# Sums of eight targets' rows kept in four PSUM banks during the matrix fill

## What was changed

Visits are still taken in turns of four. A product is now added up in PSUM: its bank is the window's number modulo four, read into registers of TensorE, and ScalarE copies a bank out when the window's last visit is done and writes zeros into it for its next window. One store goes out per window (392 in all). The one-hots of a turn are made for two visits by VectorE alone, and for the other two by both engines, GpSimd making the 128x196 one with the weight. Two turns' one-hots have room at a time. The diff, cut to its core (in the second part the lines taken out are left out, since the kernel above shows them):

```diff
@@ -139,12 +140,13 @@ allocate
-    m.v_key, m.v_hi, m.v_w, m.win_no = (m.big[:, at + n * VISITS:at + (n + 1) * VISITS] for n in range(4))
+    m.v_key, m.win_no = (m.big[:, at + n * VISITS:at + (n + 1) * VISITS] for n in (0, 1))
+    m.v_hw = m.big[:, at + 2 * VISITS:at + 4 * VISITS].rearrange("p (v n) -> p v n", n=2)
...
+    m.v_win = m.gx_all[0:1, VISITS:2 * VISITS].bitcast(I32)
+    m.win_end = m.gx_all[0:1, 0:NWIN].bitcast(I32)
@@ dense_plan
+            nc.vector.memset(win_last[:, NWIN - 1:NWIN], float(VISITS))
+            nc.vector.scalar_tensor_tensor(out=win_last[:, 0:NWIN - 1], in0=win_at[0:1, 1:NWIN], scalar=1.0 / WIN,
+                                           in1=m.ps[0:1, 4, 1:NWIN], op0=ALU.mult, op1=ALU.add)
...
+            nc.vector.tensor_copy(m.win_end[:, :], win_last)
...
-            nc.vector.memset(m.v_keep[:, 0:1], 0.0)
-            step(nc.vector.tensor_tensor(m.v_keep[:, 1:VISITS], win_no[:, 1:VISITS], win_no[:, 0:VISITS - 1], ALU.is_equal))
-            step(nc.vector.tensor_tensor(spill, spill, win_no[0:1, :], ALU.subtract))
-            nc.vector.tensor_copy(home[:, VISITS - 1:VISITS], win_no[0:1, VISITS - 1:VISITS])
-            step(nc.vector.tensor_tensor(spill[:, 0:VISITS - 1], spill[:, 0:VISITS - 1], m.v_keep[0:1, 1:VISITS], ALU.mult))
-            step(nc.vector.tensor_tensor(home[:, 0:VISITS - 1], spill[:, 0:VISITS - 1], win_no[0:1, 0:VISITS - 1], ALU.add))
-            nc.vector.tensor_copy(m.v_home[:, :], home)
+            nc.vector.tensor_copy(m.v_win[:, :], win_no[0:1, :])
...
+            for c in range(TC):
+                ins = nc.tensor.matmul(m.ps[0:1, 4, 0:NWIN], m.ones[0:TP, 0:1], full[:, c, :], start=(c == 0),
+                                       stop=(c == TC - 1))
@@ -1604,15 +1606,20 @@
 
 def dense_fill(nc, m):
 
...
+    spots = m.one_hots[:, 0:2 * RING * P].rearrange("p (n q) -> p n q", n=2 * RING)
+    his = m.work[:, :, 0:RING * HIS].rearrange("p n (u h) -> p n u h", u=RING)
+    staged = m.big[:, 0:RING * HIS].rearrange("p (n h) -> p n h", n=RING)
+    zeros = m.xl[:, :, :, :].rearrange("p n k d -> p (n k d)")[:, 0:HIS]
+    numbers = m.lin[:, :, 0:4].rearrange("p o (u n) -> p o u n", u=2)
     filler = m.iota_b[:, :].unsqueeze(1).to_broadcast([P, K, P])
...
+    turns, rounds = VISITS // RING, NWIN // RING
+
+    def in_pairs(eng, turn, count):
+        turn(0, 0)
+        turn(1, 1)
+        with eng.Fori(1, count // 2, 1) as i:
+            turn(2 * i, 0)
+            turn(2 * i + 1, 1)
 
     with ExitStack() as ctx:
         s = Stage(nc, "fill")
@@ -1620,76 +1627,87 @@
 
         @block.vector
         def _(dve):
...
+            def turn(i, odd):
+                v, at = i * RING, odd * RING
+                need(dve, s("made"), v - 2 * RING + 2)
+                nc.vector.tensor_tensor(his[:, odd, 0:2, :], m.hi_no[:, :].unsqueeze(1).to_broadcast([P, 2, HIS]),
+                                        m.v_hw[:, bass.ds(v, 2), 0:1].to_broadcast([P, 2, HIS]), ALU.is_equal
+                                        ).then_inc(s("near_high"), 1)
+                for u in range(2):
+                    nc.vector.tensor_scalar(spots[:, at + u, :], m.iota_row[:, :], m.v_key[:, bass.ds(v + u, 1)],
+                                            m.v_hw[:, bass.ds(v + u, 1), 1:2].rearrange("p a n -> p (a n)"),
+                                            ALU.is_equal, ALU.mult).then_inc(s("near_spot"), 1)
+                need(dve, s("made"), v - 2 * RING + 4)
+                nc.vector.tensor_tensor(spots[:, at + 2:at + 4, :], m.iota_row[:, :].unsqueeze(1).to_broadcast([P, 2, P]),
+                                        m.v_key[:, bass.ds(v + 2, 2)].unsqueeze(2).to_broadcast([P, 2, P]),
+                                        ALU.is_equal).then_inc(s("far_spot"), 1)
+            nc.vector.memset(zeros, 0.0).then_inc(s("zeros"), 1)
+            in_pairs(dve, turn, turns)
 
         @block.gpsimd
         def _(pool):
...
+            def turn(i, odd):
+                v = i * RING
+                need(pool, s("far_high"), 2 * (i - 1))
+                nc.gpsimd.tensor_copy(numbers[:, odd, :, :], m.v_hw[:, bass.ds(v + 2, 2), :]).then_inc(s("numbers"), 1)
+                pool.wait_ge(s("numbers"), i + 1)
+                for u in (2, 3):
+                    need(pool, s("made"), v + u - 2 * RING + 1)
+                    pool.sem_inc(s("place"), 1)
+                    nc.gpsimd.tensor_scalar(his[:, odd, u, :], m.hi_no[:, :], numbers[:, odd, u - 2, 0:1],
+                                            numbers[:, odd, u - 2, 1:2], ALU.is_equal, ALU.mult
+                                            ).then_inc(s("far_high"), 1)
+            in_pairs(pool, turn, turns)
 
         @block.tensor
         def _(pe):
...
+            def turn(i, odd):
+                v = i * RING
+                _, wins = nc.values_load_multi_w_load_instructions(
+                    m.v_win[0:1, bass.ds(v, RING)], engines=(mybir.EngineType.PE,), min_val=0, max_val=NWIN - 1)
+                for u in range(RING):
+                    if u < 2:
+                        pe.wait_ge(s("near_high"), i + 1)
+                        pe.wait_ge(s("near_spot"), 2 * i + u + 1)
+                    else:
+                        pe.wait_ge(s("far_high"), 2 * i + u - 1)
+                        pe.wait_ge(s("far_spot"), i + 1)
+                    pe.wait_ge(s("free"), wins[u] + 1)
+                    nc.tensor.matmul(m.ps[:, bass.ds(wins[u] & (SLOTS - 1), 1), 0:HIS].rearrange("p a h -> p (a h)"),
+                                     spots[:, odd * RING + u, :], his[:, odd, u, :], start=False, stop=True, skip_group_check=True
+                                     ).then_inc(s("made"), 1)
+                    nc.tensor.matmul(m.ps[:, SLOTS + u, :], m.ident_b[:, :], filler, start=True, stop=True)
+            pe.wait_ge(s("zeros"), 1)
+            for n in range(SLOTS):
+                nc.tensor.matmul(m.ps[:, n, 0:HIS], m.ident[:, :], zeros, start=True, stop=True).then_inc(s("free"), 1)
+            in_pairs(pe, turn, turns)
+
+        @block.scalar
+        def _(act):
+            def turn(i, odd):
+                _, ends = nc.values_load_multi_w_load_instructions(
+                    m.win_end[0:1, bass.ds(i * RING, RING)], engines=(mybir.EngineType.Activation,), min_val=1,
+                    max_val=VISITS)
+                for u in range(RING):
+                    slot = m.ps[:, (odd * RING + u) % SLOTS, 0:HIS]
+                    act.wait_ge(s("made"), ends[u])
+                    need(act, s(f"stored{u}"), 16 * i)
+                    nc.scalar.copy(staged[:, u, :], slot).then_inc(s("staged"), 1)
+                    act.wait_ge(s("staged"), i * RING + u + 1)
+                    nc.scalar.copy(slot, zeros).then_inc(s("free"), 1)
+            act.wait_ge(s("zeros"), 1)
+            in_pairs(act, turn, rounds)
 
         @block.sync
         def _(sp):
...
+            def body(i, u):
+                w = i * RING + u
+                sp.wait_ge(s("staged"), w + 1)
+                sp.dma_start(m.dense_d.rearrange("(w p) h -> w p h", p=P)[bass.ds(w, 1)].rearrange("a p h -> (a p) h"),
+                             staged[:, u, :]).then_inc(s(f"stored{u}"), 16)
+            groups(sp, body, rounds)
+            for u in range(RING):
+                sp.wait_ge(s(f"stored{u}"), 16 * rounds)
```

More of the change, by code:

```diff
@@ L52 @@
 VISITS = 1176
+SLOTS = 4
 DENSE_AT = 5 * TC * P
@@ L141, in allocate @@
     at = DENSE_AT + 4 * VISITS
-    m.v_key, m.v_hi, m.v_w, m.win_no = (m.big[:, at + n * VISITS:at + (n + 1) * VISITS] for n in range(4))
+    m.v_key, m.win_no = (m.big[:, at + n * VISITS:at + (n + 1) * VISITS] for n in (0, 1))
+    m.v_hw = m.big[:, at + 2 * VISITS:at + 4 * VISITS].rearrange("p (v n) -> p v n", n=2)
     m.gx_all = sb("gx", [P, RING * K * TAB3])
     m.gx = m.gx_all[:, :].rearrange("p (n k w) -> p n k w", n=RING, k=K)
-    m.v_keep = m.gx_all[:, 2 * VISITS:3 * VISITS]
     m.hi_no = m.gx_all[:, 3 * VISITS:3 * VISITS + HIS]
-    m.v_home = m.gx_all[0:1, VISITS:2 * VISITS].bitcast(I32)
+    m.v_win = m.gx_all[0:1, VISITS:2 * VISITS].bitcast(I32)
+    m.win_end = m.gx_all[0:1, 0:NWIN].bitcast(I32)
     m.gi = sb("gi", [P, 2, RING * K], I32)
@@ L203, in allocate @@
                  (("t", 2 * D), ("r", 2 * D), ("g0", TAB3), ("g1", TAB3), ("g2", TAB3))}
-    m.dense_d = dram("dense_d", [(NWIN + RING) * P, HIS])
+    m.dense_d = dram("dense_d", [NWIN * P, HIS])
     soft = (("t", H0), ("g0", H3), ("g1", H3), ("g2", H3))
@@ L1483, in dense_plan @@
     tile_col = m.rows[0:TP, 5 * VISITS + 8:5 * VISITS + 8 + TC]
-    spill, home = m.XT[0:1, 0:VISITS], m.gx[0:1, 0, :, :].rearrange("p k w -> p (k w)")[:, 0:VISITS]
+    at = 5 * VISITS + 128
+    win_last = m.rows[0:1, at:at + NWIN]
     def third(n):
@@ L1509, in _ @@
             count(visit_no, [[1, VISITS]])
-            count(m.hi_no[:, :], [[1, HIS]])
-            count(spill.rearrange("p (v n) -> p v n", n=RING), [[0, VISITS // RING], [1, RING]], NWIN
```

(24 more changed lines are left out.)

## The program it belongs to

```python
def _L2_gnn_ref(emb, edge_weight, row, col, num_layers):
    w = edge_weight[:, None]
    X = emb
    for _ in range(num_layers):
        msgs = w * X[col]
        X = jax.ops.segment_sum(msgs, row, num_segments=n)
    return X
...
x = _layernorm(x + _L0_gnn_ref(x, ..., edge_index), axis=-1)
x = _layernorm(x + _L1_gnn_ref(x, ..., src, dst, edge_type_86), axis=-1)
x = _layernorm(x + _L2_gnn_ref(x, edge_weight, src, dst, 3), axis=-1)
x = _layernorm(x + _L3_gnn_ref(x, edge_index, edge_weight1, ...), axis=-1)
```

## The kernel as it stood

| what | value |
|---|---|
| time, median of 3 runs (lowest, highest) | 9743.06 us (9742.08, 9764.5) |
| span of the profiled execution | 9784.7 us |
| TensorE busy, whole span | 7267.9 us (74%) |
| VectorE busy, whole span | 6309.0 us (64%) |
| GpSimd busy, whole span | 4750.2 us (49%) |
| first and last add of the fill (line 1628) start at | 3056.9 and 4148.3 us |
| stores of the fill | 1176 of 98.0 KB |

### Its profile

The page is one execution under the profiler, slowest core; times in us unless marked ns, Lnnn a source line. Parts: engine busy times, 40 slices in busy tenths (PEclk is TensorE's granted clock), DMA queues, the critical chain, the costliest instruction groups (busy, mean ns, idle before and its releaser), DMA issues. The chain is left out here.

```text
span 9784.7 us, 183231 instructions
## 1 busy us (share of the span) xinstructions
PE 7267.9 (74%) x30867; PEld 5487.5 (56%) x30868; DVE 6309.0 (64%) x11370; ACT 907.5 (9%) x3742; POOL 4750.2 (49%) x5670
## 2 busy tenths in 40 slices
PE   1899969899997777756666639866663986666388
PEld 1899969788884334313444427644442774444266
DVE  1333356688865777701777867667786776778777
ACT  0222211100010000001000002200000220000012
POOL 0777610477644888800777710077771006777200
PEclk9999999899988999965888869788896987889698
DMA  9444445455531333384777756367775636777564
GB/s 43 112 120 121 118 138 188 118 156 153 152 107 59 108 108 108 114 318 176 185 189 191 195 135 171 104 180 188 192 197 138 168 113 169 189 190 197 140 167 122
DMA packets 1717751, 1476.66 MB, mean 151 GB/s; under 512 B 951333, under 2 KB 1311774, under 8 KB 1717140
## 3 DMA queue, kind: packets, MB, share of 16 engines
q1 hardware_dynamic: 1427508, 891.54, 35.0%
q0 software_dynamic: 163424, 409.43, 16.6%
q10 hardware_dynamic: 126720, 174.54, 4.9%
HBM read 1110.02 MB, written 364.81 MB: 151 GB/s over the span
## 5 line engine op out<-in xcount | busy, mean ns | idle before, releaser
L620 POOL DMA_INDIRECT gx<-table_g,gi x2352 | 2227.6, 947 | 799.2 <-issue 642.7
L859 PE MATMUL ps<-rows,oh 128*128 x5280 | 1728.4, 467 | 1070.5 <-POOLq L597 651.9
L859 PEld LDWEIGHTS ps<-rows,oh 128*128 128x128 f32 x5280 | 1113.2, 227 | 1657.1 <-POOLq L597 855.0
L1196 PE MATMUL ps<-work,oh 128*128 128x273 f32 (+1 forms) x7040 | 1662.8, 405 | 296.5 <-DVE work L1150 251.1
L1196 PEld LDWEIGHTS ps<-work,oh 128*128 128x128 f32 x7040 | 1360.4, 228 | 597.8 <-issue 220.7
L593 POOL COPY gi<-src_i 128x16 int32 (+1 forms) x250 | 51.2, 205 | 2322.5 <-ACTq L694 1669.5
L1150 DVE TENSOR_TENSOR work<-rows,xl 128x1024 f32<-128x1024 f32 (+1 forms) x880 | 872.7, 992 | 473.0 <-PE ps L1196 272.8
L736 DVE TENSOR_TENSOR work<-gx,ps 128x768 f32<-128x768 f32 x660 | 629.9, 954 | 688.5 <-PE ps L861 610.5
L1657 POOL TENSOR_SCALAR oh<-gx,lin 128x196 f32<-128x196 f32 x1176 | 906.2, 785 | 81.7 <-POOL lin L1653 81.2
L1382 PE MATMUL ps<-work,oh 128*128 128x272 f32 x3520 | 861.9, 398 | 45.5 <-issue 32.8
L620 POOL DMA_INDIRECT gx<-table_r,gi x784 | 742.5, 947 | 309.6 <-issue 195.6
(11 more groups left out here) (291 smaller groups left out, 7800.1 us busy)
## 6 DMA issues: line engine op xcount, KB each, us to landing
oh<-hot_d SPq DMA_DIRECT2D x880, 256.0 KB, 2.7
oh<-hotT_d SPq DMA_DIRECT2D x660, 256.0 KB, 3.0
dense_d<-big SPq DMA_DIRECT2D x588, 98.0 KB
dense_d<-big ACTq DMA_DIRECT2D x588, 98.0 KB, 1.8
hotT_d<-ohT SPq DMA_DIRECT2D x220, 256.0 KB
hot_d<-oh ACTq DMA_DIRECT2D x220, 256.0 KB, 2.0
ohT<-hotT_d SPq DMA_DIRECT2D x220, 256.0 KB
xs_g<-gx SPq DMA_DIRECT2D x660, 64.0 KB
```

The costliest lines, as they stand in the source:

```text
L620: pool.indirect_dma_start(m.gx[:, u, k, 0:w], None, table, bass.IndirectOffsetOnAxis(m.gi[:, odd, u * K + k:u * K + k + 1].bitcast(U32), 0 ...
L859: ins = nc.tensor.matmul(to, turned, rows, start=True, stop=not adds)
L1196: ins = nc.tensor.matmul(sums(u), m.oh[:, u, k, :], rhs(u % 2)[:, k, :], start=(k == 0), stop=(k == K - 1))
```

## On the chip

New time over old: 1.0016, so close to no change.

The change makes the kernel slightly slower. Over 20 runs of each, the kernel before took 9745.0 us (median; 9737.5 to 9768.4) and the kernel after 9763.9 us (9748.4 to 9774.1), a ratio of 1.0016 with a 95% interval of 1.001 to 1.0022. The forecast was 9530 us. The spans of the two profiled executions (9784.7 before, 9761.2 after) differ the other way; each is one execution, and a difference of 0.2% is not read from them. Lengths of stages can be compared: from its first instruction to the first of the layers that follow, the fill took 1096.3 us before and 1092.1 us after.

What follows compares the result with a forecast made beforehand. GpSimd's one-hots were taken to bound the fill at 3.72 us a turn; TensorE would then set 3.0 us, 882 us instead of 1095, so 9743 - 213 gives about 9530 us, 8 times in 10 between 9410 and 9660 us.

Steps and rivals of the forecast that it cites:

- What bounded the kernel before: In the fill, GpSimd sets the pace: four one-hots of 785 ns, a copy and waits, 3.77 us against 3.72 a turn.
- I take 3.0 us a turn: In the fill after the change, TensorE sets the pace at 3.0 us a turn: 882 us, 213 us less.
- partly behind the matmuls: TensorE's added register work, four loads of 305 ns and several operations of 151 ns a turn, is partly hidden.
- the upper end of the range: In the fill, the slow end of the 8-in-10 range: 3.45 us a turn, 9660 us in all.
- The other side: In the fill, TensorE's registers and products run in series: 5.4 us a turn, end near 10230 us; chance of slower 0.08.
- costs the same: In the fill, GpSimd's one-hot with a second operation still takes 785 ns, so GpSimd needs 2.2 us a turn.
- VectorE and ScalarE fit beneath: In the fill, VectorE needs at most 1.7 us and ScalarE at most 2 us a turn, both below TensorE.
- The plan loses nothing: In the plan, a few short VectorE steps beside TensorE's products go away, changing the time by nothing.

## Looking back

### Why the prediction was wrong

The main cause of the outcome is TensorE's sequencer. To add up in PSUM, TensorE needs each visit's window number in a register. Loading four and checking them against their bounds takes 1.54 us of a turn of 3.71 us (with the load and the checks made twice, the fill grew by 453.6 us over 294 turns), another 0.45 us of waits and address work comes with each of the four visits, and the steps between turns and the end of the loop add 0.31 us on average. In the trace this stream is 3.7 us a turn and pauses nowhere for more than 0.2 us, except at the two ends of the fill. It alone is as long as the turn that GpSimd's one-hots set before (3.73 us). With only TensorE's checks taken away the kernel took 9561.9 us, 0.979 of the kernel before.

- **What bounded the kernel before: right.** It was GpSimd's four one-hots. With all four given back to GpSimd, in a kernel without any checks, the fill is 1031 us and the ratio 0.996.
- **"I take 3.0 us a turn", with register work "partly behind the matmuls": this step failed.** It took the products as the long stream and the registers as an addition to it. They are two streams side by side, and the longer one counts: with the constants product taken out, a third of the matmul instructions, the fill stayed at 1090 us. The sequencer's came to 3.71 us a turn and the products' to 2.18 us (4 x 0.545). The measured turn lies above even the 3.45 us of the upper end of the range. The term was mis-sized too. The forecast had four loads of 305 ns and several register operations, "partly" hidden, without a price for the part that is not; it is one load of 331 ns for all four, but with four checks of 0.287 us (1.15 us). It left out that every wait and address operation costs about 0.1 us although its record shows 32 to 51 ns. When the checks are gone the turn is 2.94 us, close to the forecast's 3.0, for another reason: the sequencer still sets it, and the likeness is luck. The checks could have been seen before. The loads that the forecast took its 305 ns from (line 844, 880 of them) have one check each:

```profile
L844 PEldq SEQ_ASSERT  x880: 18/18/24, 242.3 to 9121.5; - x176
```

- **The other side: the right stream, the wrong sum.** The forecast's rival case, that TensorE's sequencer cannot hide its registers, named what happened and had a chance of 0.08. But it put registers and products in series (5.4 us a turn, 10230 us; 9880 us with half of the register work). They run side by side, so the outcome was 3.71 us and 9763.9 us.
- **GpSimd's one-hot "costs the same" with a second operation: wrong, without effect here.** It took 1115 ns against 785. With the second operation left out GpSimd had 0.29 us less per one-hot and the ratio stayed at 1.002. With TensorE's checks gone GpSimd is 90% busy, so there it comes close to mattering.
- **VectorE and ScalarE fit beneath: right.** VectorE was busy 42% of the fill, and without ScalarE's own checks the ratio was the same 1.0016.
- **The plan loses nothing: wrong by 6.6 us.** It went from 85.8 to 92.4 us in the trace. It gained 14 matmul instructions (492 ns each at the median, 6.2 us busy) that find the last visit of every window, ahead of the signal that VectorE waits for.
- **What became of the gain.** The time that the engines no longer need was turned into waiting for TensorE's sequencer. The split alone, with VectorE still adding, gave 0.981 at no register cost; with the sums in PSUM and their registers on top it gave 1.0016. The sums in PSUM without the split, even with no checks, gave 0.996, a gain of 0.4%. They pay when the split and a lean sequencer come with them: together, with no checks, one-operation one-hots on GpSimd and one bank wait per turn, 0.960, and 0.952 with still fewer sequencer instructions and without the constants product.

The fill is 4 us shorter than before and the plan 7 us longer, 2 us more in all; the measured loss is 19 us (10 to 21). Where the rest arises is not settled. From the start of the layers to the end, single profiled executions of all these kernels differ by 21 us, and ahead of the plan by 29 us, so the traces can't place it.

### What to carry to other kernels

Count an engine's sequencer as an engine of its own: add up, by start-to-start distance, all loads, checks, waits and address operations of one turn, and compare that sum with the engines' busy time. When every engine grows idle at an unchanged length and one's idle time is put down to "issue", look at the register instructions on that engine's queue, and at how long it pauses between two of them: here its pauses of over 0.2 us came to 2.10 us a turn before the change and to 0.01 us after it. Prefer the half of a change that needs no numbers in registers (here 0.981 alone), and where numbers are needed, load several at once, mask instead of checking where the program guarantees the bounds, and wait once per group.

### What the hardware showed beyond that

- A checked number costs TensorE's sequencer 0.287 us, and a load of four numbers about 0.4 us (1.54 less 1.15). A wait or an address operation takes 0.1 us from its start to the next one's, with records of 32 to 51 ns. ScalarE's checks cost nothing in time; ScalarE was busy for 23% of the fill.
- Without the product of constants the granted clock was 0.77 at a turn of 3.71 us and 1.00 at a turn of 2.33 us, although TensorE's matmul instructions per turn were the same; TensorE was busy for 64% and 69% of the fill. With the product but at a turn of 5.26 us it was 0.84. In none of these cases did it set the length of the fill.
- GpSimd's one-hot with two operations took 1115 ns with VectorE 42% busy, and 1301 ns in the kernel with the split alone, where VectorE was 92% busy; with one operation 784 to 832 ns. No run changes VectorE's work alone, so the link between the two is not shown.
